# Transposes between the first two score pairs of a step instead of behind them

**Profiler page.** The page is one execution under the profiler, slowest core; times in us unless marked ns, Lnnn a source line. Parts: engine busy times, 40 slices in busy tenths (PEclk is TensorE's granted clock), DMA queues, the critical chain, the costliest instruction groups (busy, mean ns, idle before and its releaser), DMA issues.

```text
span 1035.3 us, 24630 instructions
## 1 busy us (share of the span) xinstructions
PE 930.8 (90%) x8246; PEld 553.6 (53%) x8247; DVE 679.1 (66%) x1555; ACT 492.5 (48%) x961; POOL 400.7 (39%) x387
## 2 busy tenths in 40 slices
PE   6899998989989989899887778999898999999995
PEld 3123322323333333233232236999798989999995
DVE  2878788887887888888867162555444545555553
ACT  2177775776767767767566412222222222222221
POOL 4026165183382651843805631323222323232232
PEclk9599999999999999999898579999899999999998
DMA  5432543534426445255252533353453353535332
GB/s 137 139 121 90 192 144 125 177 101 170 152 95 206 144 135 174 95 170 163 94 164 82 192 123 72 42 126 57 112 126 48 46 127 46 127 46 127 51 44 38
DMA packets 102125, 119.55 MB, mean 115 GB/s; under 512 B 31093, under 2 KB 92565, under 8 KB 98997
## 3 DMA queue, kind: packets, MB, share of 16 engines
q1 hardware_dynamic: 85440, 82.71, 26.8%
q0 software_dynamic: 14064, 34.51, 14.3%
q10 hardware_dynamic: 2564, 1.62, 0.5%
HBM read 70.34 MB, written 48.17 MB: 114 GB/s over the span
## 4 chain that ended last, share of the span: by engine, by line
PE 66%; DVE 14%; DMA 8%; ACT 5%; issue 4%; POOL 1%; SPq 0%; POOLq 0%; DVEq 0%; ACTq 0%
PE PV L1320 15%; PE A L1307 14%; PE PV L1184 11%; DVE mx L738 7%; PE A L1159 6%; PE Bp L1170 5%; PE M L1062 4%; PE M L1104 3%; ACT pT L633 3%; DMA meta_in<-rows_d 3%; PE M L1070 3%; DMA out_rows<-pvs,meta_id 2%; DVE xn L730 2%; PE M L1088 1%; PE M L1295 1%
## 5 line engine op out<-in xcount | busy, mean ns | idle before, releaser
L738 DVE TENSOR_REDUCE mx<-A 128x1 f32<-128x512 f32 x512 | 327.0, 682 | 90.1 <-PE A L1159 89.6
L633 ACT ACTIVATE pT<-Bp 128x512 f32<-128x512 f32 x512 | 282.6, 597 | 151.4 <-PE Bp L1170 147.7
L486 POOL DMA_INDIRECT out_rows<-pvs,meta_id x68 | 114.1, 1678 | 284.9 <-DVE pvs L1018 272.7
L690 ACT ACTIVATE xt<-A 128x512 f32<-128x512 f32 x136 | 81.3, 598 | 265.6 <-DVE xnT L1011 252.2
L1320 PE MATMUL PV<-whl,xnT 128*128 128x256 f16 x1632 | 191.9, 275 | 10.7 <-DVE xnT L1011 10.7
L1307 PE MATMUL A<-xT,whl 128*128 128x128 f16 x3264 | 193.8, 219 | 2.8 <-DVE xT L1001 2.0
L1170 PE MATMUL Bp<-qst,kst 50*128 50x512 f16 x512 | 175.1, 403 | 22.8 <-ACT pT L633 20.0
L1159 PE MATMUL A<-kst,qst 48*128 48x512 f16 x512 | 173.7, 408 | 22.4 <-DVE mx L738 13.5
L1307 PEld LDWEIGHTS A<-xT,whl 128*128 128x128 f16 x3264 | 187.8, 98 | 5.8 <-issue 3.2
L1320 PEld LDWEIGHTS PV<-whl,xnT 128*128 128x128 f16 x1632 | 157.7, 99 | 30.2 <-DVE xnT L1011 12.2
L1184 PE MATMUL PV<-pT,vaug 128*32 128x512 f32 x1024 | 146.8, 647 | 1.2 <-ACT pT L633 1.2
(11 more groups left out here) (153 smaller groups left out, 850.0 us busy)
## 6 DMA issues: line engine op xcount, KB each, us to landing
wst<-in_w SPq DMA_DIRECT2D x16, 1024.0 KB, 6.9
wsp<-wsh SPq DMA_DIRECT2D x16, 1024.0 KB, 4.0
whl<-wsp POOLq DMA_DIRECT2D x8, 2048.0 KB, 8.7
xrow<-rows_d SPq DMA_DIRECT2D x71, 128.0 KB, 2.2
ct<-in_ctxT SPq DMA_DIRECT2D x9, 512.0 KB, 4.8
scr_k<-parts SPq DMA_DIRECT2D x32, 128.0 KB
kst<-scr_k SPq DMA_DIRECT2D x64, 64.0 KB, 2.1
scr_q<-parts SPq DMA_DIRECT2D x32, 128.0 KB
```

The source lines that it names most:

```text
L486: pool.indirect_dma_start(out, bass.IndirectOffsetOnAxis(meta_id[:, 0:1], axis=0), ys, None, compute_op=ALU.add).then_inc(S["scat"], 16)
L633: nc.scalar.activation(pT[:, s % 2, HEADS[j], :], Bp[:, j % 2, :], ACT.Exp, scale=DH ** -0.5 / UP ** 2).then_inc(S["exp"], 1)
L690: nc.scalar.activation(hf[:, T * k:T * k + T], A[:, k, :], ACT.Gelu, scale=1.0 / WSC).then_inc(S["gelu"], 1)
L738: v.tensor_reduce(mx[:, S_ // 4 % 2, head, qt:qt + 1], A[:, bank["a", k], :], AX.X, ALU.max).then_inc(S["red"], 1)
```

**Timings so far.**

| what | before |
|---|---|
| median time of 3 runs | 1030.15 us (1029.61 to 1037.1) |
| the profiled execution's own time | 1036.89 us |
| its span in the profile | 1035.3 us |
| PE, DVE, ACT, POOL busy over the span | 930.8, 679.1, 492.5, 400.7 us |
| PE, DVE, ACT busy from 60 to 600 us (540 us) | 480.86, 423.60, 366.81 us |
| granted TensorE clock from 60 to 600 us | 0.94 of full speed |
| PE busy in `A` (L1159), `Bp` (L1170), values (L1184) | 173.7, 175.1, 146.8 us |

**Reference program.**

```python
def reference(x, ctx_1024, ...):                       # x, ctx_1024: (8, 512, 256) f32
    x = x + _L0_xattn_ref(_layernorm(x, axis=-1), ctx_1024, ctx_1024, ...)
    x = x + _L0_ffn_ref(_layernorm(x, axis=-1), L0_ffn_router_w, L0_ffn_w1, L0_ffn_w2)
    return x

# attention, 16 heads of 16
    scores = jnp.einsum('bthd,bshd->bhts', wq, wk) / jnp.sqrt(jnp.float32(DH))
    probs = jax.nn.softmax(scores, axis=-1)
    attn = jnp.einsum('bhts,bshd->bthd', probs, wv)
# then wo; then 8 experts of 256x1024x256 with gelu, the best 2 of 8 for each token
```

**Patch.** The call of `middle` moves from behind the second score pair (`j == 1`) to behind the first (`j == 0`); the value products stay behind the second. In the ring plan the bank of the transposed maxima is now given out after one score tile of the step instead of two. The order on the other engines is written as before.

```diff
                         score_b(b, s, j, first)
-                        if j == 1:
+                        if j == 0:
                             middle(s)
-                            if not (first and s == 0):
-                                values(b, s - 1, first)
+                        if j == 1 and not (first and s == 0):
+                            values(b, s - 1, first)
                     end(s)
...
-            tiles += scores[:2]
+            tiles += scores[:1]
             if s % 4 == 2 and not (b == B - 1 and s == 14):
                 tiles.append(("max", 4 * b + s // 4 + 1))
-            tiles += scores[2:]
+            tiles += scores[1:]
```

**Predicted.** The prediction took TensorE to set attention's pace. Gain -5, breaks +4, second pair behind fixed waits +4 and maxima +1 made +4 us on 1030.15, rounded down to 1033 us for slack elsewhere, range 1025 to 1041.

**After the run.** Run time went up by 1.2%.

| | before | after |
|---|---|---|
| median time (10 executions each) | 1030.14 us (1028.43 to 1043.34) | 1044.85 us (1036.58 to 1052.0) |
| ratio, 95% interval | | 1.012 (1.0082 to 1.0158) |
| profiled execution, its span | 1036.89, 1035.3 us | 1044.41, 1042.8 us |
| first to last value products (attention) | 540.6 us | 548.2 us |
| DVE busy from 60 to 600 us | 423.60 us | 426.87 us |

The change makes the kernel 1.2% slower, some 12 us by the ratio, 14.7 us by the medians. The two profiled executions differ by 7.5 us only, and nearly all of that lies in attention (548.2 - 540.6 = 7.6 us); the profile before was one of the longer executions of its kernel.

A forecast was written before the change was run, and what follows sets the result against it.

The forecast's parts named there:

- the maxima, asked for one pair earlier: Transposed maxima in the middle of steps, asked for one score pair sooner: about +1 us.
- first premise: In attention TensorE sets the pace, busy for 89% of the stretch from 60 to 600 us.
- The breaks: Pairs taken apart in 68 steps: about 0.08 us each, 5.4 us at most, say +4, steps 11 to 14 absorbing some.
- the second pair behind other fixed waits: Before xn transposes and logits, the second pair no longer fills time: 0.31 us x 14 = +4 us.
- The gain: Transposes fill hidden exponential waits: some 0.5 us in step 9, perhaps 0.25 in step 3; -5 us over seven batches.
- The way to the other side: Evener scores halve the 19.5 us of exponential waits and cut some maxima waits, breaks cost nothing: 1021 us.

The follow-up runs named there:

- second trace: Another trace of the kernel before, with nothing changed, of an execution of 1027.77 us.

**Why the prediction was wrong.**

The prediction was 1033 us, in a range of 1025 to 1041; the kernel took 1044.85 us, 1.2% more than before.

**The main cause.** The change also asks for the transposed maximum (the last row maxima of a group, turned round and handed to the scores) one score pair sooner, and in step 14 that is a moment at which VectorE is behind. With this one maximum put back behind the second pair, and everything else of the change left in, the kernel took 1031.98 us, 1.0003 of before, where the change took 1044.85. With the four maxima early and no transpose moved it took 1.0107 of before (1.0016 to 1.0197); with the transposes early and no maximum moved, 1027.1 us (0.9978). The prediction gave the maxima, asked for one pair earlier, "about +1 us" in a sum of +4. That term was the step that failed. It was mis-sized by an order: +11 us by the kernel that moves the maxima alone, though with a wide interval, and 0.0142 of the time, 15 us, between the kernel with the transposes alone and the whole change. Without that term the prediction's sum is +3, and the kernel with the transposes alone was measured at -2 us; at the mean clock of the kernel before (0.953) it would lie at +3, an estimate from the spread of the executions.

Behind the term stands the prediction's first premise, that TensorE sets the pace because it is busy for 89% of attention. That is an average of all steps. The prediction did say that steps 11 to 14 are bound by VectorE, but used it only to take something off the price of the breaks.

**Why they cost so much.** A transposed maximum waits for the last of sixteen reductions. In steps 11 to 14 VectorE does the routing beside the reductions and is the limit: in the 4.7 us up to the maximum of step 14 it is busy for 4.67. The maximum therefore runs at the same moment whatever stands before it on TensorE, 4.74 us behind the value products of step 13 before and 4.76 us after (4.54 to 4.77 in the middle batches of both). What stands in front of it is free, what stands behind it is paid. The change moved a score pair from the free to the paid side. The value products then came 1.23 us behind the maximum in place of 0.68, and VectorE, which had been given one tile instead of two to go on with, stood still for 0.88 us. The transposed maxima's wait for these reductions went from 2.7 to 13.2 us in attention. Steps 13 to 15 take 15.48 us with the change, on average of six batches, 14.26 with the maximum of step 14 put back and 13.36 with all maxima late. That is 7 and 13 us over six batches.

**The clock's part.** TensorE is at 1.2 GHz in place of 2.4 for a few microseconds in most batches, in both kernels, near the waits of steps 12 to 14. Where that falls ahead of the maximum, VectorE sets the time and the slower matmuls cost nothing: in the batch shown, 0.65 of the clock in the 4.7 us ahead of it, and steps 13 to 15 take 13.97 us. After, TensorE worked through at full clock, waited 2.08 us, and fell to half clock behind the maximum, with 0.59 in the next 4.2 us, where it is the limit: 15.89 us. Averaged over six batches, steps 13 to 15 went from 14.69 to 15.48 us. The mean clock of whole executions is hardly different (0.951 after, 0.952 to 0.954 before), so its amount explains 1 to 2 us of the 12 (by the spread of the executions, 0.64 us for 0.001 of clock). How much of the rest is its place and how much the wait itself, no run separates. By the Trainium skill, "TensorE: Matmul & The Clock Gate", Part 1, the half clock is the state of rest, activity lifts it, and the gate runs free of the kernel. The traces fit that in part: steps 13 to 15 of one batch code take 13.98 and 16.11 us in one execution of before, but with the transposes alone early they take the same in all six batches, 13.34 to 13.37 us. What decides between early and late in a batch isn't shown.

**The breaks and the second pair behind other fixed waits: right.** About 0.08 us was forecast for every place at which the pairs are taken apart; steps 2, 5 and 6 are each 0.10 us longer. (The 68 places of the prediction are 67 in the code.) The Trainium skill, "TensorEngine Tiling (Array Packing)", Key Properties, says that a change of tiling mode drains the engine; it gives no price, and the pairs here use part of the rows where the transposes use all, with 0.10 us measured. That the drain is what costs them isn't shown. The forecast of 0.31 us for a pair that no longer fills the time before the xn transposes came out as +0.33 us in step 4; step 10, with the logits behind a wait of the same kind, has +0.51, and steps 9 to 12 together -0.09. The early maximum isn't what makes step 10 long: with the maxima late it is 0.71 us longer, and the logits' wait is 1.09 us where it is 0.60 with the change, since the maximum then no longer fills part of it.

**One more cost of the maxima was missed.** Step 7 is 0.37 us longer. VectorE still negates the maxima after the reduction of the second score tile, and that tile now comes behind them. Their bank comes free later, and the fourth tile of step 6 waits for it (0.20 us, ended by that negation). With the maxima late in steps 2, 6 and 10 that lengthening is 0.00. It is no net cost, though: with the transposes early, a late maximum makes one break more, and steps 2 and 6 are then 0.25 us longer in place of 0.10. Steps 2 to 8 cost 0.84 us a batch with these maxima early and 0.77 with them late.

**The gain: right where it was looked for, and not in the sum.** Half a microsecond was to be hidden in step 9 and a quarter in step 3; the steps became 0.59 and 0.17 us shorter. The prediction counted this as -5 us. With the transposes early in those two steps alone the kernel took 1035.81 us, 1.0045 of before: the time won is there at the end of step 12 (14.33 us for steps 9 to 12 instead of 14.87), and 0.3 to 0.6 us a batch go back in step 13. There one operation of VectorE's routing, which now starts almost together with a product of GpSimd, takes 1.33 us in place of 0.79, and TensorE waits for the reduction behind it. The half clock took more than the rest (15.90 us for steps 13 to 15 in place of 14.69).

**The way to the other side** (fewer waits for exponentials) did show, 19.5 to 15.0 us, and the score tiles' waits for reductions fell too, 13.2 to 8.7 us. But the breaks were not free, and the waits of the transposed maxima, 10.5 us more, took up more than either.

**What stays open.** That putting the maximum of step 14 back takes the loss away doesn't mean that it makes the whole loss alone. Counted from the kernel with the transposes alone early, the maximum of step 14 added by itself costs 0.0058 of the time (6 us), the three others by themselves 0.0025, and all four 0.0142 (15 us). The parts fall short of the sum by some 6 us; the clock explains about 2, the intervals of 0.3 to 0.4% each can cover the rest, and no run tells whether the maxima cost more together than apart. The profiled executions also show the stage of the experts, which the change doesn't touch, at 384 us (second trace) and 387 before and 388 after (first to last product of the first expert layer), so single executions are no measure for a few microseconds.

**What to carry to other kernels.**

When an operation waits for a moment that another engine sets, sort the work around it into what can stand in front of it (free) and what must stand behind it (paid), step by step, from the step in which that engine is behind and not from an average of all steps. Filling a wait with the transposes and leaving the maximum as late as it could be gave the shortest steps 13 to 15 of all kernels here (13.36 us against 14.69). Time won in one step is worth only what the next engine-bound stretch lets through.

**What the runs showed of the hardware that was not expected.**

Half clock for a few microseconds can be free or cost over 2 us, by where it falls. Steps 13 to 15 of identical code took 13.98 to 16.11 us within one execution of before.

One operation of VectorE (L787) took 0.42 to 1.33 us for the same work. In the middle batches of all eight traces it ended 0.27 to 0.29 us behind a GpSimd product that was under way when it started, so it was the longer the sooner it began beside that product; with steps 3 and 9 alone early, half a microsecond gained ahead of it was lost in it.

The half clock is also regular in ways that follow the order of the work: with the transposes early and the maxima late the six batches lie within 0.03 us (13.34 to 13.37) and the mean clock was 0.961, the highest of all kernels; with the maximum of step 14 early they alternate between 14.3 and 15.7 us.
